# A two-layer gated block with two expert mixtures: weights held back until the first gathers, row stores on another queue, shared tiles reordered

**Profile.** How to read it: one execution, slowest core, us unless ns; L and a number is a source line. 1 busy time by engine, 2 the same in 40 slices (tenths; PEclk the granted TensorE clock), 3 DMA queues, 4 the chain that set the end, 5 groups by cost and what they waited for, 6 DMA issues and landing times.

```text
span 410.2 us, 5304 instructions
## 1 busy us (share of the span) xinstructions
PE 339.9 (83%) x1524; PEld 249.9 (61%) x1524; DVE 176.0 (43%) x578; ACT 123.3 (30%) x318; POOL 147.8 (36%) x154
## 2 busy tenths in 40 slices
PE   8973423999999999999999999606997999999920
PEld 6633311677777777777777777405765677777710
DVE  2584891333333333432343333376394433334406
ACT  1635300122222222222222222427364333333310
POOL 0113222023323232323232211332188777777520
PEclk9985555999999999999999999855699999999985
DMA  8999999511121162112272881232001333334237
GB/s 247 341 323 310 309 301 269 178 26 38 27 38 27 38 190 38 27 39 31 35 218 41 283 239 32 27 102 79 24 2 43 95 99 105 101 101 104 79 109 248
DMA packets 21617, 50.90 MB, mean 124 GB/s; under 512 B 2920, under 2 KB 11368, under 8 KB 20568
## 3 DMA queue, kind: packets, MB, share of 16 engines
q1 hardware_dynamic: 13592, 34.73, 27.0%
q0 software_dynamic: 7616, 14.95, 16.4%
q10 hardware_dynamic: 384, 0.89, 0.7%
HBM read 39.29 MB, written 11.27 MB: 123 GB/s over the span
## 4 chain that ended last, share of the span: by engine, by line
PE 71%; DMA 12%; DVE 9%; POOL 3%; ACT 2%; issue 2%; SPq 0%; DVEq 0%; POOLq 0%
PE bank L1220 27%; PE bank L1202 21%; PE bank L1264 11%; PE bank L1193 5%; PE bank L1052 4%; DMA rows<-xn 3%; DMA x_in<-rows,route_tok 2%; DMA sums<-y_sb,route_dst 2%; DVE st L678 2%; DMA wgu<-results 2%; DMA xs<-x 2%; PE bank L1112 1%; DVE xs L772 1%; ACT xn L494 1%; DVE z L754 1%
## 5 line engine op out<-in xcount | busy, mean ns | idle before, releaser
L1220 PE MATMUL bank<-wgu,xT 128*128 x368 | 112.4, 459 | 0.6 <-DVE xT L951 0.6
L1202 PE MATMUL bank<-wdn,hT 120*128 (+2 forms) x428 | 102.9, 380 | 3.0 <-ACT hT L569 2.3
L1220 PEld LDWEIGHTS bank<-wgu,xT 128*128 128x128 f32 x368 | 69.2, 193 | 34.0 <-issue 2.8
L380 POOL DMA_INDIRECT x_in<-rows,route_tok x53 | 52.1, 983 | 93.7 <-PE bank L1052 72.7
L1202 PEld LDWEIGHTS bank<-wdn,hT 120*128 120x128 f32 (+1 forms) x428 | 77.0, 190 | 14.1 <-issue 3.4
L388 POOL DMA_INDIRECT sums<-y_sb,route_dst x23 | 36.4, 1584 | 73.2 <-ACT y_sb L584 54.8
L951 DVE COPY xT<-bank 128x256 f32<-128x256 f32 x53 | 22.5, 425 | 73.1 <-PE bank L1052 73.1
L558 ACT ACTIVATE th<-bank 128x344 f32<-128x344 f32 x46 | 21.0, 457 | 106.6 <-PE bank L1220 106.6
L931 DVE SCALAR_TENSOR_TENSOR hh<-th,bank 128x344 f32<-128x344 f32 x46 | 23.4, 508 | 60.3 <-ACT th L558 60.3
L1264 PE MATMUL bank<-wgu,xT 128*128 x120 | 40.7, 462 | 1.7 <-DVE xT L951 1.7
L392 POOL DMA_INDIRECT results<-y_sb,route_dst x30 | 29.6, 986 | 14.3 <-ACT y_sb L651 7.3
(11 more groups left out here) (144 smaller groups left out, 342.6 us busy)
## 6 DMA issues: line engine op xcount, KB each, us to landing
wgu<-gu SPq DMA_DIRECT2D x8, 1376.0 KB, 33.0
wdn<-wd SPq DMA_DIRECT2D x8, 720.0 KB, 36.9
wgu<-gu SPq DMA_DIRECT2D x3, 1408.0 KB, 7.8
wdn<-wd SPq DMA_DIRECT2D x5, 576.0 KB, 8.3
wgu<-results SPq DMA_DIRECT2D x4, 512.0 KB, 5.7
wgu<-gu SPq DMA_DIRECT2D x1, 1056.0 KB, 5.4
xn<-xt SPq DMA_DIRECT2D x4, 256.0 KB, 7.5
xs<-x SPq DMA_DIRECT2D x4, 256.0 KB, 7.5
```

The lines of the kernel that those rows point to most:

```text
L380: nc.gpsimd.indirect_dma_start(out=x_in[:, t % RING, :], out_offset=None, in_=rows, in_offset=bass.IndirectOffsetOnAxis(ap=m.tok[:, t:t + ...
L1202: last = mm(psum[7][:, 0:H], hT[0:m.wide, j * P:(j + 1) * P], wd(j), start=(j == 0), stop=(j == m.chunks - 1))
L1220: last = mm(psum[2 * c + g][:, 0:CH0], xT[:, r, k * P:(k + 1) * P], wgu[:, bass.ds(at + (k * 4 + 2 * c + g) * CH0, CH0)], start=(k == 0), ...
```

**Starting point.**

| quantity | value |
|---|---|
| median of 3 runs | 411.92 us (410.69 to 413.15) |
| profiled execution: its own time | 412.42 us |
| its span in the trace | 410.2 us |
| PE busy | 339.9 us (83%) |
| DVE / ACT / POOL busy | 176.0 / 123.3 / 147.8 us |
| chain that ended last | PE 71%, DMA 12%, DVE 9%, POOL 3%, ACT 2% |
| one first-mixture tile on PE in that chain (steady) | 8.1 us |
| one second-mixture tile on PE in that chain (steady) | 2.49 us |
| the last scatter of the second mixture, its DMA alone | 2.40 us |
| bytes moved | 50.90 MB, mean 124 GB/s; 301 to 341 GB/s from 10 to 62 us |

**Computes.**

```python
x = x + jnp.tanh(g_xattn[0]) * _L0_xattn_ref(_layernorm(x), ctx_512, W_k, b_k, ln_gamma, ln_beta)
x = x + jnp.tanh(g_ffn[0]) * _L0_ffn_ref(_layernorm(x), router_w, gate_w, up_w, down_w)
x = x + jnp.tanh(g_xattn[1]) * _L1_xattn_ref(ctx_512, _layernorm(x), W, b)
x = x + jnp.tanh(g_ffn[1]) * _L1_ffn_ref(_layernorm(x), gate_w, w1, w2, w3, sw1, sw2, sw3)

# _L0_xattn_ref: softmax over a normalised score matrix, rows of 256
kv = k_v @ W_k.T + b_k
sim = (p @ kv) @ kv.T / 16;  attn = softmax((sim - mean) * rsqrt(var + eps) * gamma + beta)
# _L0_ffn_ref: 8 experts, inner width 688, top 2 of the router's logits
y[e] = (silu(x @ gate_w[e].T) * (x @ up_w[e].T)) @ down_w[e].T;  out = sum_e combine[:, e] * y[e]
# _L1_xattn_ref: 0.6 * sigmoid(si + sj + b) + 0.4 * x
# _L1_ffn_ref: 15 routed experts and one shared, inner width 176, top 2 of a softmax; out = y + z (shared)
```

**Patch.** SyncE sends for four experts' weights only, then stores sums and xn itself pair by pair (GpSimd stored xn before), and sends for the other four when the second gather has landed. TensorE waits for each slot's expert through a counter w0_order that is compared with a register, in place of waits for all. Exponentials are written in place in z, without a wait for the last pair's use of e; on ScalarE they stand ahead of the row normalisation, on TensorE score(3) stands ahead of turn_pair(0), and two floors() and one norm_terms() move on VectorE. Some filler matmuls are added. In the second mixture four shared tiles stay ahead of the routed slots and four follow them, and the gathers start after the first four.

```diff
@@ SyncE
+            def load_expert(n):   # the two dma_start of weights n, as before
+            def mark_expert(n):
+                sp.wait_ge(w0_here[n], 32)
+                sp.nop().then_inc(w0_order, 1)
+            for n in range(AT_ONCE):          # AT_ONCE = 4
+                load_expert(n)
+            for b in range(B):
+                sp.wait_ge(x1_made, 2 * b + 2)
+                sp.dma_start(sums_t[:, 2 * b:2 * b + 2, :], xs[:, 2 * b:2 * b + 2, :]).then_inc(base_stored, 16)
+                sp.wait_ge(mix[0].xn_ready, 2 * b + 2)
+                sp.dma_start(rows_t[:, 2 * b:2 * b + 2, :], xn[:, 2 * b:2 * b + 2, :]).then_inc(mix[0].rows_stored, 16)
...
+            sp.wait_ge(mix[0].x_loaded[1], 16)
+            for n in range(AT_ONCE, E0):
+                load_expert(n)
...
@@ GpSimd
                 rstd(b - 1, mix[0].var, mix[0].rstd)
-                if b >= 2:
-                    store_rows(b - 2)
             rstd(B - 1, mix[0].var, mix[0].rstd)
-            store_rows(B - 2)
-            store_rows(B - 1)
...
-            for i in range(NT):
-                if i + 2 < NT:
+            for i in range(NS):               # NS = 4
+                if i + 2 < NS:
                     hidden_shared(i + 2)
                 pool.wait_ge(z_copied, i + 1)
                 nc.gpsimd.tensor_tensor(xs[:, i, :], edge[:, i, :], xs[:, i, :], ALU.add).then_inc(z_added, 1)
-                if i >= EARLY:
-                    if i == EARLY:
-                        ready_to_gather(m1)
-                    gather(m1, i - EARLY)
-            exchange(m1, NT - EARLY)
+            ready_to_gather(m1)
+            exchange(m1, 0)
@@ ScalarE
             def exps(b):
                 act.wait_ge(z_ready, b + 1)
-                since(act, x1_made, 2 * b)
                 for i in (2 * b, 2 * b + 1):
-                    nc.scalar.activation(e[:, i % 2, :], z[:, i % 4, :], ACT.Exp, bias=nmx[:, i:i + 1],
+                    nc.scalar.activation(z[:, i % 4, :], z[:, i % 4, :], ACT.Exp, bias=nmx[:, i:i + 1],
...
+            exps(1)
             copy_xnTs0(0)
-            exps(1)
             square(3)
+            exps(2)
+            copy_xnTs0(1)
             norm_rows(mix[0], 0)
-            copy_xnTs0(1)
-            exps(2)
+            exps(3)
+            copy_xnTs0(2)
             norm_rows(mix[0], 1)
-            copy_xnTs0(2)
-            exps(3)
...
@@ VectorE
+            floors(2)                         # ahead of score_var(0)
+            floors(3)
...
+                    if m.n == 0 and b == 1:   # in route(), after the second pair's maxima
+                        norm_terms(B - 1, mix[0].rstd, mix[0].terms)
...
+            dve.wait_ge(z_added, NS)
+            add_late(NS)                      # xs += edge for a late shared tile
+            add_late(NS + 1)
+            combine(m1, 0)
+            add_late(NS + 2)
+            combine(m1, 1)
...
@@ TensorE
+                    if m.n == 0 and i % 2 == 1 and i < 2 * NT - 4:   # in inverse()
+                        mm(psum[1][:, 0:D], ones, filler[:, 0:D], start=True, stop=True)
...
             score(2)
+            score(3)
             turn_pair(0)
-            score(3)
...
             inverse(mix[0])
+            keep_warm(4)
...
             def gate_up0(t, r):
-                at = owner(m, t) * GU0
+                expert = owner(m, t)
+                at = expert * GU0
                 pe.wait_ge(m.xT_copied, t + 1)
+                pe.wait_ge(w0_order, expert + 1)
...
-            for i in range(NT):
-                if i == NT // 2:
-                    inverse(m1)
+            for i in range(NS):
                 turn_h(m1, i, i % 2)
...
+            inverse(m1)
+            turn_x(m1, 0, 0)
+            pe.wait_ge(m1.experts_ready, 1)
+            gate_up_slots(0, 0, owner(m1, 0))
             turn_x(m1, 1, 1)
...
             def step1(s, r):
...
+                elif s < LATE - 2:            # LATE = S1 + 4
+                    gate_up1(r % 2, xnT[:, NS + s + 2 - m1.S, :], SHARED)
...
+                else:
+                    pe.wait_ge(z_copied, NS + s - m1.S)
+                    down_shared(s + NS)
-            steps(step1, m1.S)
+            steps(step1, LATE)
```

More of the change, by code:

```diff
@@ L18 @@
 NT = T // P
+NS = NT // 2
+AT_ONCE = 4
 KH = H // P
@@ L30 @@
 S0, S1 = most_tiles(E0), most_tiles(E1)
+LATE = S1 + NT - NS
 NF0, NF1 = -(-F0 // P), -(-F1 // P)
@@ L60 @@
 H_TRI, H_ONE, H_LO, H_ALL = 0, P, 2 * P, 3 * P
-EARLY = 3
 RING = 4
@@ L133, in build @@
         z = sb("z", [P, 4, N])
-        e = sb("e", [P, 2, N])
         st = sb("st", [P, NT, 6])
@@ L171, in build @@
         w0_here = [sem(f"w0_here{i}") for i in range(E0)]
+        w0_order = sem("w0_order")
         w1_here = [sem(f"w1_here{i}") for i, _ in enumerate(second_weights())]
@@ L187, in build @@
         mix_ready, mixed = sem("mix_ready"), sem("mixed")
-        half_shared, gu_copied, z_copied, z_added = (
-            sem("half_shared"), sem("gu_copied"), sem("z_copied"), sem("z_added"))
+        half_shared, gu_copied, z_copied, z_added, late_added = (
+            sem("half_shared"), sem("gu_copied"), sem("z_copied"), sem("z_added"), sem("late_added"))
         sj_done, si_done, si_copied, edge_th, edge_c_ready, edge_ready = (
@@ L306, in _ @@
             sp.dma_start(ch[:], const_h).then_inc(constb_here, 16)
-            for n in range(E0):
+            def load_expert(n):
                 sp.dma_start(wgu[:, n * GU0:(n + 1) * GU0], gu0[n]).then_inc(w0_here[n], 16)
                 sp.dma_start(wdn[0:FC0, n * WD0:(n + 1) * WD0], wd0[n]).then_inc(w0_here[n], 16)
+            def mark_expert(n):
[8 more added lines that the diff above has]
+                sp.dma_start(rows_t[:, 2 * b:2 * b + 2, :], xn[:, 2 * b:2 * b + 2, :]).then_inc(mix[0].rows_stored, 16)
+            sp.dma_start(sums_t[:, NT, :], xs[:, NT - 1, :]).then_inc(base_stored, 16)
+            for n in range(AT_ONCE):
+                mark_expert(n)
+            sp.wait_ge(mix[0].x_loaded[1], 16)
+            for n in range(AT_ONCE, E0):
+                load_expert(n)
+            for n in range(AT_ONCE, E0):
+                mark_expert(n)
             for m in mix:
@@ L316, in _ @@
                 if m is mix[0]:
[L317 to L320, removed]
                     for n, (k, gu_a, gu_z, dn_a, dn_z) in enumerate(second_weights()):
@@ L360, in rstd @@
                                         ALU.pow).then_inc(ready, 1)
[L362 to L365, removed]
             rstd(0, s_var, s_rstd, fs)
@@ L629, in _, with copy_z @@
             act_on_shared(1)
-            for i in range(NT):
[L631 to L634, removed]
+            def copy_z(i, t):
+                act.wait_ge(m1.y_done, t + 1)
+                nc.scalar.activation(edge[:, i, :], psum[7][:, 0:H], ACT.Copy, scale=tg[:, 3:4]).then_inc(z_copied, 1)
+            for i in range(NS):
+                copy_hT(m1, i, i % 2)
+                if i + 2 < NS:
                     act_on_shared(i + 2)
[L636 to L639, removed]
+                copy_z(i, i)
                 if i == 1:
                     route_exps(m1)
-            tanh_half(m1, NT + 1, 1)
+            tanh_half(m1, NS, 0)
+            tanh_half(m1, NS + 1, 1)
             def step1(s, r):
[L645 to L651, removed]
-            steps(step1, m1.S)
+                copy_hT(m1, s + NS, r)
+                if s < LATE - 2:
+                    tanh_half(m1, s + (NS + 2), r % 2)
+                if s < m1.S:
+                    act.wait_ge(m1.y_done, s + (NS + 1))
+                    if s >= RING:
+                        act.wait_ge(m1.y_stored[r], s * 4 - 4 * r)
+                    nc.scalar.activation(y_sb[:, r, :], psum[7][:, 0:H], ACT.Copy).then_inc(m1.y_copied, 1)
+                else:
+                    copy_z(NS + s - m1.S, NS + s)
+            steps(step1, LATE)
         @block.vector
@@ L772, in attend @@
                     nc.vector.scalar_tensor_tensor(
-                        out=xs[:, i, :], in0=e[:, i % 2, :], scalar=cc[:, i:i + 1], in1=xs[:, i, :],
+                        out=xs[:, i, :], in0=z[:, i % 4, :], scalar=cc[:, i:i + 1], in1=xs[:, i, :],
                         op0=ALU.mult, op1=ALU.add).then_inc(x1_made, 1)
@@ L778, in _ @@
             score_var(0)
-            floors(2)
             score_norm(0)
             score_var(1)
-            floors(3)
             score_norm(1)
@@ L795, in _ @@
             norm_terms(B - 2, mix[0].rstd, mix[0].terms)
-            norm_terms(B - 1, mix[0].rstd, mix[0].terms)
             nc.vector.tensor_copy(val32[:], cf[:, C_VAL:C_VAL + 2 * NT])
@@ L901, in split_shares @@
                 for i in range(2 * NT):
+                    if i == NT:
+                        copy_xT(m, 0, 0)
                     nc.vector.tensor_scalar(lo1[:, i, :], ch[:, H_LO:H_LO + P], m.lo[:, i:i + 1], None,
@@ L943, in hidden @@
                                                    op1=ALU.mult).then_inc(half_step, 1)
```

(52 more changed lines are left out.)

**Outcome.** Change in run time: -3.4%.

The changed kernel took 396.97 us (median of 10 runs, 396.02 to 400.34) against 411.9 us before on the same chips: a ratio of 0.9656 (95% interval 0.9626 to 0.9687), 14.9 us less by the medians. The profiled execution has a span of 395.2 us against 410.2 us.

What follows compares the result with a forecast made beforehand. TensorE was taken to wait until 69 us on the last xn store and first gather beside the weight stream, then set the pace to 254 us; 15 + 1.5 + 2 gives 18.5 us: 393.5 us, range 388 to 400.

Steps and rivals of the forecast that it cites:

- The first gate product: Start of the first mixture's gate products on TensorE: near 54 us instead of 69.15, 15 us earlier.
- a quiet gather: First gather ahead of the first gate product: 2.5 us instead of 9.05 beside the weight stream, worth 6.5 us.
- the store of xn: Last store of xn before the first gather: no longer matters once four experts' weights are held back, worth 2.9 us.
- the tokens: End of the attention chain: tokens ready some 5.5 us earlier, with two waits removed and the floors out of the chain.
- Fillers: First tile of the first mixture: filler products save part of its excess (6.90 against 4.63 us), about 1.5 us.
- The second mixture: Four shared tiles moved behind the routed slots: net 2 us gained, after some 5 us of TensorE idle and late additions.
- the first routed product at 312 us: Second mixture: first routed gate product at about 312 us rather than 314.70, as four shared tiles leave the gap.
- a filled wait at the end: End of the second mixture: four shared tiles fill the wait for the last scatter and its 6.79 us read-back.
- the idle of some 5 us: Second mixture: TensorE idles some 5 us in the gap before the first routed gate product.
- The strongest way to slower: Register wait ahead of each of 23 gate products drains TensorE's queue: 0.9 us each, 21 us, giving about 414.5 us.
- The sum: Whole kernel: 15 us at the first gate product, 1.5 from fillers, 2 in the second mixture, 18.5 us gained.

**Why the prediction was right in its range and main term, and wrong about the second mixture.**

**The main cause.** The kernel gained 14.9 us because the first gate product of the first mixture starts at 54.75 us instead of 69.15. What makes that possible is that only four of eight experts' weights are in the queue: with all eight sent for at the start and everything else of the change kept, the product starts at 89.10 us and the kernel takes 432.55 us, 20 us more than before the change. With all eight ahead of them, the first five of SyncE's stores took 4.83 to 8.60 us each to issue, and the rows that the gather reads were stored behind them. The hold by itself (four experts' weights first, the others after the second gather), put into the old kernel, moves the product to 63.07 us, 6.1 us earlier, and the time by 6.1 us at the medians (405.91 against 412.06 us). The other 8.3 us, from 63.07 to 54.75, are by the traces 5.0 us of earlier tokens (54.99 to 50.04 us) and 3.6 us of the copy of the turned slot, which no longer stands behind VectorE's split of the shares, the preparation of the mixing weights (4.02 us from turn to copy with the hold alone, 0.45 us with the change), less 0.2 us between tokens and turn. These two were read off traces and not run one by one, nor was the move of the row stores to SyncE.

**The first gate product, forecast near 54 us, 15 us earlier: right** (54.75, 14.4 earlier). The steps under it: a quiet gather was put at 2.5 us and took 2.97; the store of xn was said to drop out of the chain, worth 2.9 us, and did (from the tokens to the gather's start 3.84 us before and 0.48 after, 3.4 us); the tokens were said to come 5.5 us earlier and came 4.8. One step was missing: the sum took for granted that nothing but the gather lay between the tokens and the product. In the old order VectorE's share split did, hidden by the slow gather; the hold alone therefore gave 6.1 us, and not the 9.6 that the gather and the store add up to. The change also moved that copy, which the prediction had not counted, so for this step it was luck that the sum held.

**Fillers, forecast 1.5 us: the time came, its cause is not shown apart.** The first gate product takes 4.90 us against 6.90, and 16.35 us are gained by the third tile. The granted clock is 1.00 from 54 us on with the change; with the hold alone, without the new fillers, it is 0.50 until 68 us and the product takes 7.58 us. But TensorE also stood idle for longer there, and no run leaves out the fillers alone.

**The second mixture, forecast 2 us faster: wrong.** Changed alone in the old kernel it gave 413.39 against 412.19 us, a ratio of 1.0019 (0.9991 to 1.0046): no gain. The forecast took the first routed product at 312 us, 2.7 us ahead, and a filled wait at the end. The first came (the first routed product gained 2.5 us on the stage's start, the first shared gate product). At the end the late shared tiles do run beside the last scatter and the read-back, but that wait is no shorter. Three costs took this lead back and 2.2 us more. First, TensorE's work thins out, it stands idle 3.85 us for the gather, and the clock falls:

```profile
280.00:288.00 8.00, 6.29 (x39) 4.56 (x37) 7.79 (x21) 4.49 (x15) 5.41 (x9) 1.00 0.00 0
288.00:290.00 2.00, 0.81 (x6) 0.39 (x4) 1.63 (x7) 0.26 (x1) 0.72 (x1) 0.72 0.00 0
290.00:302.00 12.00, 7.38 (x16) 3.93 (x16) 4.25 (x15) 0.69 (x3) 6.36 (x7) 0.50 0.25 66
303.00:376.00 73.00, 73.00 (x344) 53.39 (x343) 28.53 (x85) 27.58 (x86) 49.91 (x51) 1.00 0.32 94
```

These are the changed kernel's busy times by stretch (PE, weight loads, DVE, ACT, POOL) with the granted clock third from the end: 1.00 (2.4 GHz) to 288 us, 0.50 (1.2 GHz) from 290 to 302. The fall begins between 288 and 290 us, where TensorE is busy for 0.81 us of 2; the idle stretch begins only at 289.39 us. Two gate products of four matmuls cost 2.71 us instead of 1.45, and by the fourth slot 2.3 us of the lead were gone. With filler products put into the gap they took 1.45 us. The Trainium skill, "TensorE: Matmul & The Clock Gate", section "What's actually happening", says that the slow clock is the default and activity releases it; the trace agrees, the clock being 0.50 through the idle stretch and back at 1.00 from 303 us, after TensorE had been at work again since 293.23 us. The prediction had named the idle of some 5 us and not priced it.

Second, the rewritten step waits for the last result's copy before it loads the expert's number into a register, where the old one loaded first. The down product then starts late: slots come every 2.56 us instead of 2.49 for much of the stage, 1.5 us over 26 of them. The Trainium skill, "DMA: Bandwidth & Descriptors", section "Latency and other measured facts", gives a tensor_load a floor of about 600 ns; this trace's TENSOR_LOAD records are shorter, 0.30 us in the middle of 106 and 0.49 us in the slot at 361 us, and the measurement decides. In that slot the copy that the load waits for ends at 361.35 us, and the down product's weight load starts 1.01 us later.

Third, the end grew by 1.0 us: from the last routed gate product to VectorE's end it takes 20.95 us (371.26 to 392.21) against 19.94 before (387.62 to 407.56). The last down product now stands behind a shared gate product and starts 3.62 us after the last routed gate product, against 3.00, and the read-back takes 7.01 us against 6.79. This is one profile of each kernel, and no run takes this cost away by itself. The 2.5 us ahead, less 2.3, 1.5 and 1.0, make up the loss of about 2.2 us.

With the load put ahead of that wait and a filler in the gap, the changed kernel took 393.46 us and the second mixture's stretch, from the first shared gate product to VectorE's end, 114.65 us, 2.0 us shorter than before the change (116.6). The mechanism of the forecast was thus sound, and by these profiles its size right, once the first two costs were gone; as written, the costs cancelled it.

**The strongest way to slower, a wait on a register that drains TensorE before each of 23 products: it did not show.** A tile of the first mixture takes 8.1 us in both kernels, 4.63 of them the gate products.

**The sum.** 15 + 1.5 + 2 was forecast, 18.5 us; the traces give 16.35 by the third tile, and some 1.2 more where the second mixture starts, which one profile of each kernel can't tell from chance (its part is the landing of the last two scatters, 4.91 and 3.65 us before, 3.61 and 3.67 after). The second mixture took 2.2 us back, and 14.9 us remain by the medians: inside the range of 388 to 400 us, 3.5 us above the value given.

**What to carry to other kernels.**

A load that is not needed for tens of microseconds should not be in the queue when a short transfer lies on the critical path; and before stores are moved to the engine that issues the bulk loads, the loads ahead of them must be few enough that the issue doesn't block. When a wait is shortened, list what else had been hidden in it: here a share split on VectorE was worth 3.6 us as soon as the gather was fast. When independent work is moved out of a gap to the end, price the clock of what follows the gap and the thin work ahead of it, and keep address loads ahead of the waits that they need not follow.

**What was not expected of the hardware.**

A DMA issue on SyncE is not always short. With all eight experts' weights ahead of them, SyncE's first five store issues took 4.83 to 8.60 us each, against some 0.4 us with four. The trace of the kernel before had it too: SyncE took 21.34 us to issue four stores, while GpSimd issued four of the same size beside the same stream in 0.73 to 0.94 us each. The Trainium skill, "DMA: Bandwidth & Descriptors", section "Issuing engines are not separate DMA queues", says that several issuing engines save only the time of the issue, "which is usually small relative to the DMA itself". The first half agrees with the trace of before, where a store issued by GpSimd took 11.76 us beside SyncE's stream; for the second, with eight experts' weights ahead, the measurement decides otherwise: the issue of one 256 KB store (7.87 us) was longer than the landing of the last one (7.37 us).
